# Softmax phases of a macaron block: VectorE's small dependent steps of expert choice, statistics and positions placed between its large operations, and counts kept per batch

**Profiler page.** One profiled execution on the slowest core, in us unless ns is written; L12 is line 12 of the kernel. 1 busy time (PEld: TensorE's weight loads), 2 busy tenths in 40 slices (PEclk: granted clock), 3 DMA queues, 4 the chain that ended last, 5 costly groups with the idle time before them and its releaser, 6 DMA issues.

```text
span 1303.0 us, 33801 instructions
## 1 busy us (share of the span) xinstructions
PE 1014.6 (78%) x11644; PEld 747.3 (57%) x11644; DVE 1052.0 (81%) x2291; ACT 810.4 (62%) x1282; POOL 549.0 (42%) x802
## 2 busy tenths in 40 slices
PE   3799888888837998467888868998888888479980
PEld 2576666666625666345455546676666666356650
DVE  5689999999977887675588866899999999768876
ACT  2679877777734555355565647687876877445550
POOL 4303446555663666311033340024555565736660
PEclk9999999999968999666898979899999999689995
DMA  3674233224202332343122206201110110023226
GB/s 107 216 218 127 83 103 115 89 83 147 76 29 77 86 88 67 114 137 102 51 64 65 66 1 196 63 28 42 51 43 31 49 46 16 32 77 87 89 65 200
DMA packets 146339, 111.57 MB, mean 86 GB/s; under 512 B 15664, under 2 KB 140848, under 8 KB 146224
## 3 DMA queue, kind: packets, MB, share of 16 engines
q1 hardware_dynamic: 124080, 78.70, 21.0%
q0 software_dynamic: 9088, 18.76, 4.0%
q10 hardware_dynamic: 13056, 12.59, 2.8%
HBM read 43.49 MB, written 59.82 MB: 79 GB/s over the span
## 4 chain that ended last, share of the span: by engine, by line
DVE 35%; issue 21%; PE 17%; ACT 13%; POOL 7%; DMA 3%; ACTq 2%; DVEq 1%; POOLq 0%; SPq 0%
DVE negm L1079 8%; POOL ys L1507 4%; DVE negm L1083 3%; DVE p_lo L1342 3%; ACT pf L926 2%; DVE pf L1349 2%; DVE p_lo L1091 2%; PE banks L453 2%; DVE x_all L1046 2%; ACT p_hi L788 2%; PE banks L449 2%; ACT xn L715 1%; PE banks L488 1%; PE banks L491 1%; DVE p_lo L1095 1%
## 5 line engine op out<-in xcount | busy, mean ns | idle before, releaser
L771 ACT ACTIVATE pf<-banks 128x1536 f32<-128x1536 f32 x128 | 185.8, 1451 | 111.2 <-PE banks L475 109.7
L1091 DVE TENSOR_TENSOR p_lo<-pf,p_hi 128x1536 f16<-128x1536 f32 x128 | 223.9, 1749 | 1.8 <-ACT p_hi L788 1.3
L1507 POOL DMA_INDIRECT ys<-y_out,dest x156 | 149.7, 960 | 117.3 <-ACT y_out L932 92.3
L788 ACT CAST p_hi<-pf 128x1536 f16<-128x1536 f32 x128 | 188.6, 1474 | 2.0
L1455 POOL DMA_INDIRECT xs<-n_all,slot x128 | 164.0, 1281 | 55.3 <-issue 37.8
L1484 POOL TENSOR_SCALAR rs<-mv 128x2 f32<-128x2 f32 x32 | 47.4, 1481 | 326.1 <-DVE mv L1153 269.9
L1079 DVE TENSOR_REDUCE negm<-banks 128x4 f16<-128x1024 f32 x128 | 155.9, 1218 | 19.9 <-PE banks L453 10.6
L475 PEld LDWEIGHTS banks<-ident,negm 128*128 128x128 f16 x1536 | 120.8, 99 | 80.8 <-issue 6.8
L475 PE MATMUL banks<-ident,negm 128*128 128x128 f16 x1536 | 151.6, 222 | 0.0
L468 PE MATMUL banks<-qst,kst 96*128 96x512 f16 x384 | 149.8, 390 | 2.0 <-ACT pf L771 2.0
L453 PE MATMUL banks<-kst,qst 96*128 96x128 f16 x1536 | 129.5, 220 | 0.0
(11 more groups left out here) (211 smaller groups left out, 2465.2 us busy)
## 6 DMA issues: line engine op xcount, KB each, us to landing
xs<-zeros SPq DMA_DIRECT2D x128, 130.0 KB
qk_d<-p_hi ACTq DMA_DIRECT2D x48, 256.0 KB, 2.2
x_nats<-xs SPq DMA_DIRECT2D x78, 130.0 KB
qst<-qk_d SPq DMA_DIRECT2D x192, 48.0 KB
kst<-qk_d SPq DMA_DIRECT2D x48, 192.0 KB
pf<-ys SPq DMA_DIRECT2D x32, 256.0 KB, 3.2
v_hl<-v_all SPq DMA_DIRECT2D x48, 136.0 KB
qk_d<-p_lo SPq DMA_DIRECT2D x96, 64.0 KB, 1.7
```

Source lines behind the costliest of these rows:

```text
L771: nc.scalar.activation(pf[:, g % 2, :, :, :].rearrange(flat), banks_t[:, :, :].rearrange("p a b -> p (a b)"), ACT.Exp, scale=HD ** -0.5).t ...
L788: nc.scalar.copy(p_hi[:, g % 2, :, :, :].rearrange(flat), pf[:, g % 2, :, :, :].rearrange(flat))\
L1091: nc.vector.tensor_tensor(lo, pf[:, g % 2, :, :, :].rearrange(flat), hi, ALU.subtract)\
L1507: nc.gpsimd.indirect_dma_start(ys, bass.IndirectOffsetOnAxis(ap=dest[:, t % YB, h:h + 1], axis=0), y_out[:, t % YB, h, :], None).then_inc( ...
```

**Timings so far.**

- median of 3 runs: 1300.97 us (1299.47 to 1308.64)
- the profiled execution's own time: 1304.77 us
- its span: 1303.0 us
- busy over the span: TensorE: 1014.6 us (78%)
- VectorE: 1052.0 us (81%)
- ScalarE: 810.4 us (62%)
- GpSimd: 549.0 us (42%)
- granted TensorE clock, mean: 0.903

**Reference program.**

```
x = x + 0.5 * ffn(norm(x))      # softmax sublayer, first
x = x + linear_attention(norm(x))
x = x + 0.5 * ffn(norm(x))      # the same softmax sublayer again

ffn(x):  h = layernorm(x); y = x + softmax_attention(h) @ wo + bo     # 16 heads of 8, causal
         h = layernorm(y); scores = h @ gate_w                        # 8 experts
         the two best experts of each token, softmax over their two scores
         y + sum over the two: weight * w3_e( silu(h w1_e) * (h w2_e) )
```

**Patch.**

```
+        base = sb("base", [P, B + 1, E])
-        topf = sb("topf", [P, T, 2])
...
             def maxima(ph, b, g):
+                maxima_far(ph, b, g)
+                maxima_near(ph, b, g)
...
+            def back_stats(ph, b):
...
+                nc.vector.bn_stats(st2[:, 0, :], y2[:, 0, :])
+                nc.vector.bn_stats(st2[:, 1, :], y2[:, 1, :]).then_inc(ph["cv_back"], 1)
+
+            def back_aggr(ph, b):
+
+                ve.wait_ge(ph["cv_back"], (b + 1) * ph["back_links"])
...
+            def choose_mark(ph, b):
+
+                ve.wait_ge(ph["cv_route"], 2 * b + 2)
+                apart(ve)
+                nc.vector.tensor_copy(n2_all[:, bass.ds(2 * b, 2), P + 1], topi[:, :, 0])
                 nc.vector.tensor_tensor(onehot2[:, b, :, :, :],
                                         iota_e[:, :].unsqueeze(1).unsqueeze(1).to_broadcast([P, T, 2, E]),
-                                        topf[:, :, :].unsqueeze(3).to_broadcast([P, T, 2, E]), ALU.is_equal)\
+                                        topi[:, :, 0:2].unsqueeze(3).to_broadcast([P, T, 2, E]), ALU.is_equal)\
                     .then_inc(ph["top_in"], 1)
...
             def place_of(ph, b):
 
-                c = Chain(ve, ph["cv_place"], b)
                 ve.wait_ge(ph["filled"], fill_no(ph, b, "rank") + 1)
-                c.link(nc.vector.tensor_tensor(pos[:, b, :, :], mx[:, 0:T * E].rearrange("p (t e) -> p t e", t=T),
-                                               base[:, :].unsqueeze(1).to_broadcast([P, T, E]), ALU.add))
-                nc.vector.tensor_tensor(base[:, :], mx[:, T * E:(T + 1) * E], base[:, :], ALU.add)\
+                nc.vector.tensor_tensor(pos[:, b, :, :], mx[:, 0:T * E].rearrange("p (t e) -> p t e", t=T),
+                                        base[:, bass.ds(b, 1), :].to_broadcast([P, T, E]), ALU.add)\
+                    .then_inc(ph["ranked"], 1)
+                nc.vector.tensor_tensor(base[:, b + 1, :], mx[:, T * E:(T + 1) * E], base[:, b, :], ALU.add)\
                     .then_inc(ph["emptied"], 1)
-                ve.wait_ge(ph["emptied"], fill_no(ph, b, "rank") + 1)
-                apart(ve)
-                ve.sem_inc(ph["ranked"], 1)
...
             def iteration(ph, b, place=4, last=False, turn=0):
                 for g in range(S):
...
+                    if soft and g == 0 and place > 1:
+                        back_y(ph, b - 2)
+                    if soft and g == 3 and place > 1:
+                        choose_top(ph, b - 2)
+                    if ahead:
+                        maxima_far(ph, *ahead)
+                    if soft and g == 0 and place > 1:
+                        back_stats(ph, b - 2)
+                    if soft and g == 3 and place > 1:
+                        choose_index(ph, b - 2)
+                    if ahead:
+                        maxima_near(ph, *ahead)
+                    if soft and g == 0 and place > 1:
+                        back_aggr(ph, b - 2)
...
+                    if soft and g == 3 and place > 1:
+                        choose_sum(ph, b - 2)
                     if soft and g == 0 and place > 2:
                         place_of(ph, b - 3)
...
             def experts(ph, m):
                 c = Chain(ve, m["chain"], 0)
                 ve.wait_ge(consts, 3)
+                ve.wait_ge(ph["emptied"], fill_no(ph, B - 1, "rank") + 1)
```

More of the change, by code:

```diff
@@ L92, in build @@
         at_slot = sb("at_slot", [P, T, 2, E])
-        base = sb("base", [P, E])
+        base = sb("base", [P, B + 1, E])
         cnt = sb("cnt", [P, E])
@@ L1081, in maxima, with maxima_near @@
                                         AX.XY, ALU.max, negate=True).then_inc(ph["negm_in"], 1)
+            def maxima_near(ph, b, g):
+                if not ph["soft"]:
+                    return
                 ve.wait_ge(ph["scored"], 2 * (b * S + g) + 2)
@@ L1116, in back_add, with is_last, back_y @@
             def back_add(ph, b):
-                last = ph["soft"] and isinstance(b, int) and b == B - 1
-                if last:
+                if ph["soft"]:
+                    back_y(ph, b)
+                    back_stats(ph, b)
+                    back_aggr(ph, b)
+                    return
+                ve.wait_ge(ph["filled"], fill_no(ph, b, "b3") + 1)
+                c = Chain(ve, ph["cv_back"], b * ph["back_links"])
+                c.n = ph["back_links"] - 2
+                nc.vector.tensor_tensor(x_all[:, b, :, :], mx[:, 0:T * P].rearrange("p (t d) -> p t d", t=T),
+                                        x_all[:, b, :, :], ALU.add).then_inc(ph["emptied"], 1)
+                ve.wait_ge(ph["emptied"], fill_no(ph, b, "b3") + 1)
+                for t in range(T):
+                    ins = nc.vector.bn_stats(st2[:, t, :], x_all[:, bass.ds(b, 1), t, :].rearrange("p a d -> p (a d)"))
+                c.link(ins)
+                apart(ve)
+                for t in range(T):
+                    ins = nc.vector.bn_aggr(mv2[:, t, :], st2[:, t, :])
+                c.link(ins)
+                nc.vector.tensor_copy(mv[:, bass.ds(T * b, T), :], mv2[:, :, :]).then_inc(phases[2]["stats"], 1)
+            def is_last(b):
+                return isinstance(b, int) and b == B - 1
+            def back_y(ph, b):
+                if is_last(b):
                     ve.wait_ge(last_ctx, of_last(ph, 3))
@@ L1162, in choose, with choose_top, choose_index, choose_sum @@
             def choose(ph, b):
-                c = Chain(ve, ph["cv_route"], b * 3)
-                two = bass.ds(2 * b, 2)
+                choose_top(ph, b)
+                choose_index(ph, b)
+                choose_mark(ph, b)
+                choose_sum(ph, b)
+            def choose_top(ph, b):
                 ve.wait_ge(ph["emptied"], fill_no(ph, b, "b8") + 1)
                 apart(ve)
[L1168 to L1176, removed]
+                nc.vector.max(top[:, 0, :], gates[:, 0, :])
+                nc.vector.max(top[:, 1, :], gates[:, 1, :]).then_inc(ph["cv_route"], 1)
+            def choose_index(ph, b):
+                ve.wait_ge(ph["cv_route"], 2 * b + 1)
+                apart(ve)
+                nc.vector.tensor_tensor(prob[:, bass.ds(2 * b, 2), 0], top[:, :, 1], top[:, :, 0], ALU.subtract)
+                nc.vector.max_index(topi[:, 0, :], top[:, 0, :], gates[:, 0, :])
+                nc.vector.max_index(topi[:, 1, :], top[:, 1, :], gates[:, 1, :]).then_inc(ph["cv_route"], 1)
+            def choose_mark(ph, b):
+                ve.wait_ge(ph["cv_route"], 2 * b + 2)
+                apart(ve)
+                nc.vector.tensor_copy(n2_all[:, bass.ds(2 * b, 2), P + 1], topi[:, :, 0])
                 nc.vector.tensor_tensor(onehot2[:, b, :, :, :],
                                         iota_e[:, :].unsqueeze(1).unsqueeze(1).to_broadcast([P, T, 2, E]),
-                                        topf[:, :, :].unsqueeze(3).to_broadcast([P, T, 2, E]), ALU.is_equal)\
+                                        topi[:, :, 0:2].unsqueeze(3).to_broadcast([P, T, 2, E]), ALU.is_equal)\
                     .then_inc(ph["top_in"], 1)
+            def choose_sum(ph, b):
                 ve.wait_ge(ph["top_in"], b + 1)
@@ L1220, in iteration @@
                 for g in range(S):
[L1221 to L1225, removed]
+                    soft = ph["soft"]
+                    ahead = None if last and g + 1 == S else (b, g + 1) if g + 1 < S else (b + 1, 0)
+                    if soft and g == 0 and place > 1:
[12 more added lines that the diff above has]
+                        back_aggr(ph, b - 2)
+                    if soft and g == 1 and place > 1:
+                        x_step(ph, b - 2)
+                    if soft and g == 3 and place > 1:
+                        choose_mark(ph, b - 2)
+                    if not soft and g == 2 and place > 1:
                         back_add(ph, b - 2)
[L1227 to L1230, removed]
                     if g == 2 and place > 0:
                         back_context(ph, b - 1)
-                    if not ph["soft"]:
+                    if not soft:
                         p_low(ph, b, g, (turn + g) % 3)
@@ L1238, in iteration @@
                         p_low(ph, b - 1, S - 1)
-                    if ph["soft"] and g == 0 and place > 2:
+                    if soft and g == 3 and place > 1:
+                        choose_sum(ph, b - 2)
+                    if soft and g == 0 and place > 2:
                         place_of(ph, b - 3)
@@ L1248, in attention @@
                     ve.wait_ge(consts, 2)
-                    nc.vector.tensor_scalar(base[:, :], iota_e[:, :], float(CAP), None, ALU.mult)
+                    nc.vector.tensor_scalar(base[:, 0, :], iota_e[:, :], float(CAP), None, ALU.mult)
                 maxima(ph, 0, 0)
@@ L1284, in experts @@
                 ve.wait_ge(consts, 3)
+                ve.wait_ge(ph["emptied"], fill_no(ph, B - 1, "rank") + 1)
                 def tables():
```

(2 more changed lines are left out.)

18 lines of the change are left out of this document (8 added, 10 removed).

**Forecast.** VectorE's queue was taken to bound the 19.04 us softmax pass, with a second ring next at 17.5. Loops 33.9 us, iteration 3 1.3, iteration 2 0.8, iteration 15 1.0, tails 1.2: 38.2 saved, giving 1263 us, range 1253 to 1280.

**Effect.** The edit saved 2.8% of the run time.

The changed kernel takes **1266.20 us** (median of 4 runs, 1264.77 to 1270.38) against 1303.38 us (1299.47 to 1308.64, 4 runs) before: ratio 0.9717, 95% interval 0.9673 to 0.9762, 37.2 us faster. The forecast was 1263 us, in a range of 1253 to 1280, and a saving of 38.2 us. The profiled executions lie 40.0 us apart in span, 1303.0 and 1263.0 us.

A forecast was written before the change was run, and what follows sets the result against it.

The forecast's parts named there:

- VectorE's queue set the old pass: Softmax loop: nothing outside holds VectorE, so the pass of 19.04 us is as long as its own queue.
- Small operations cost 0.08 to 0.10 us unwaited: On VectorE: a small operation costs this start to start, and four times that when the next instruction waits for its end.
- The rival that the waits cost nothing: VectorE's gaps belong to each small operation's end, waited for or not; only the cast is saved, 1293 us; chance 0.05.
- The size of VectorE's queue: Softmax loop: the queue shrinks by 1.42 to 1.95 us, to 17.09 to 17.62 us a pass.
- The loop's jump and the register work of the indexed rows: VectorE's loop: jump behind `chosen` shows 0 to 0.18 us; register work may show ahead of the one-hot and in positions.
- The second ring: Dependency cycle from `n2_norm` through ScalarE, gates and TensorE back to `n2_norm`; 17.57 us without its two waits, setting the new pass.
- short wait: VectorE, ahead of `max` in the softmax loop, should wait a little for the gate scores.
- the ranks' wait: TensorE's ranks wait 1.23 us for `y` in the old pass; the change takes this away by moving `y` ahead 1.73 us.
- GpSimd is not held: Against the rival that GpSimd's last operation slips behind `x_step` and the next `p_low`: pass about 18.7 us, 1291 us; chance 0.04.
- TensorE's clock did not fall: Against the rival that denser softmax loops bring TensorE's clock from 0.99 to 0.81: pass 20.0 us, total 1323 us; chance 0.04.
- The sum: Whole kernel: 33.9 us from two loops of 11 passes, plus savings outside the loops, together 38.2 us saved.
- the tails: Last batch's choice and positions after the loops: only the `topf` wait and most behind `base` go, 0.6 us each, 1.2.

The follow-up runs named there:

- Filler: Two idle VectorE statistics per softmax pass behind `x_step`, in the kernel before: 1313.21 us, ratio 1.0088; the same in the changed kernel: 1268.00 us.
- cutting the ring there: ScalarE's `y_hat` moved ahead of step 1's exponentials and `keep_n2` behind the gate scores, in the kernel before: 1300.44 us, ratio 0.9990.
- `y` late: Changed kernel with `y`, statistics and aggregates together again behind the second maximum, without the wait between the statistics: 1265.90 us, ratio 0.9730.
- `y` early and the queue long: Kernel before with only sum, statistics and aggregates split and laid around the maxima: 1288.92 us, ratio 0.9901, pass 18.50 us.
- the ring cut: Changed kernel with ScalarE's `y_hat` moved ahead of step 1's exponentials and `keep_n2` behind the gate scores: 1247.43 us, ratio 0.9590.
- six fillers: Changed kernel with six idle VectorE statistics operations per softmax pass behind `x_step`: 1279.89 us, ratio 0.9823, pass 18.06 us.

**Why the prediction came out as it did.**

- **VectorE's queue set the old pass: right.** Filler there costs its full length, and cutting the ring there saves nothing.
- **Small operations cost 0.08 to 0.10 us unwaited: right.** The two `max` start 0.09 us apart and last 0.17 and 0.15. The rival that the waits cost nothing, 1293 us, falls by 27 us and by these rows. The Trainium skill's page "VectorE: DVE Perf Modes", section "Two Vector instructions with no wait between them", lets an instruction that nothing holds start before the one ahead has finished; the rows agree with that. The section that the prediction weighed, "The DRAIN you can't avoid" on the same page of the Trainium skill, makes the same exception for an operation that is not held, which the prediction left out; what it says of eight copies, that they took as long without waits as with them, these small operations do not bear out: 0.08 us from start to start without a wait stand beside 0.31 with one.
- **The size of VectorE's queue: mis-sized.** I put it at 17.09 to 17.62 us, 17.35 in the middle; it is 16.85 to 16.93, below my least bound. Start to start the parts are now: `max` 0.18 (0.16 forecast), index 0.35 (0.40), mark 0.17 (0.17 to 0.29), `chosen` 0.08 (0.09 to 0.27), `y` 0.34 (0.35), statistics and aggregates 0.39 + 0.16 = 0.55 (0.61), positions 0.16 (0.17 to 0.40); together 1.83 instead of 1.95 to 2.48. The loop's jump and the register work of the indexed rows, which I bounded at 0 to 0.53 us in all, do not show: 0.08 us lie between `chosen` and the `y` of the next pass, and as much between `pos` and `base`. Some 0.1 us more went from between large operations.
- **The second ring at 17.57 us, and the pass at 17.5: right, and the heart of it.** 17.59 in these rows, 17.61 as the mean of 11 passes. The ring was found by subtracting the waits of the old pass from it, and the estimate held within 0.02 us; the 0.1 us that I took off it for overlapping matmuls did not come. The "short wait" of VectorE for the gates is 0.66 us and not the 17.5 - 17.35 = 0.15 that follows from my sizes, as its queue is that much shorter.
- **Why the ranks' wait goes: not the deciding reason.** I wrote that the change takes it away "since `y` moves ahead by the 1.73 us of two maxima". With `y` late and the queue short the wait is gone as well; with `y` early and the queue long it is gone too, but another takes its place. It was a symptom of VectorE being last; the ring shows as soon as VectorE is not. The ring's 17.57 us need only that the wait goes, whatever takes it away.
- **GpSimd is not held: right, though closer than I put it.** GpSimd's row and its last row ahead of `x_step` at 207.01:

```profile
203.77 1.53 POOL L1533 TENSOR_SCALAR rs<-mv 128x2 f32<-128x2 f32 x1 [5.57 <-DVE mv L1176]
...
206.37 0.20 POOL L1536 TENSOR_TENSOR rs<-rs 128x2 f32<-128x2 f32 x1
```

It ends at 206.57, 0.44 us ahead of `x_step`; before, it was 217.74 - 216.73 = 1.01 us.
- **TensorE's clock did not fall: right.** 1.00 in the loop, with TensorE busy 93% of it.
- **The sum: right in total, with errors that cancel.** The loops gave 2 x 15.2 = 30.4 us by the profiles and not 33.9, mostly because the kernel before had a mean pass of 18.99 us and the changed one of 17.61; iteration 3 gave 1.9 for my 1.3, iteration 15 3.2 for my 1.0; the tails gave -0.5 where I had 1.2 saved: there VectorE stands idle 4.79 us ahead of its last `max`, 3.80 before (2.91 and 2.17 in the second phase), so the last batch's gates, which come no sooner, take back what its shorter steps save. The iterations ahead of the loop differ by 4.7 us where I had 0.8, and TensorE's granted clock can account for that. That the total is 37.2 us against 38.2 is partly luck.

**What to carry to other kernels.**

Count an engine's queue from start to start: a small dependent operation costs several times its unwaited price, and laying independent large work between the links takes the wait away. Then look for the next ring before you count the gain: take the pass, subtract the waits that the busiest engine causes, and what is left is the shortest pass that a faster engine can bring. Here 0.7 us a pass of the work saved bought nothing until two ScalarE moves cut that ring; the same moves were worthless before, so an edit that was tried without effect is worth another trial whenever the bound has changed.

**What the runs showed of the hardware.**

A loop's jump behind a VectorE operation of 0.17 us, itself behind a `p_low` of 1.75, cost nothing visible: 0.08 us to the next operation's start. Register work for indexed rows, 0.12 us behind a wait, is hidden between two small operations that do not wait.

GpSimd's indirect DMA instruction of the token scatter changed its mean length between kernels that issue the same 128 of them: 1281 ns before, 1497 after, 1609 with the ring cut, 1118 in the kernel before with filler. Costliest groups of the changed kernel (busy us, mean ns | idle before):

```profile
L1504 POOL DMA_INDIRECT xs<-n_all,slot x128 | 191.6, 1497 | 54.3 <-issue 38.2
```

In these four the shorter the pass, the longer the instruction, but six fillers (pass 18.06) gave 1191 ns, less than the kernel before at 19.04, and late `y`, at the same pass of 17.59 as the changed kernel, 1336. So the pass alone does not set it; what does stays open. None of the waits of VectorE and TensorE shown above goes back to it.
